# The choice of experts in four pieces at other units, and another order of the experts' first turn

**Trace summary.** How to read it: one execution, slowest core, us unless ns; L and a number is a source line. 1 busy time by engine, 2 the same in 40 slices (tenths; PEclk the granted TensorE clock), 3 DMA queues, 4 the chain that set the end, 5 groups by cost and what they waited for, 6 DMA issues and landing times. The chain is left out here.

```text
span 1686.1 us, 21587 instructions
## 1 busy us (share of the span) xinstructions
PE 1376.3 (82%) x7404; PEld 781.3 (46%) x7404; DVE 1037.7 (62%) x1564; ACT 815.8 (48%) x1130; POOL 588.4 (35%) x462
## 2 busy tenths in 40 slices
PE   4267587887887888774899997988887999999996
PEld 2022132243223324454534344232256888888886
DVE  2377996988698898236372642726466545455546
ACT  3557557745773653212485774767532222222221
POOL 3277786668575655120000000001112323323333
PEclk8576578999898799896999998999898999999998
DMA  5143432433243332000000000000032222223121
GB/s 168 46 140 108 159 133 82 135 122 114 81 151 109 116 125 79 0 20 1 2 1 2 1 2 3 1 2 30 4 115 59 84 87 92 88 60 89 59 62 56
DMA packets 67476, 117.66 MB, mean 70 GB/s; under 512 B 7712, under 2 KB 17184, under 8 KB 67360
## 3 DMA queue, kind: packets, MB, share of 16 engines
q1 hardware_dynamic: 67360, 116.19, 21.2%
HBM read 109.61 MB, written 6.55 MB: 69 GB/s over the span
## 5 line engine op out<-in xcount | busy, mean ns | idle before, releaser
L1242 ACT ACTIVATE probs<-banks 128x1024 f32<-128x1024 f32 (+3 forms) x320 | 269.1, 894 | 150.8 <-PE banks L1488 83.1
L224 POOL TENSOR_TENSOR h<-h,c_rep 128x1024 f32<-128x1024 f32 x128 | 302.3, 2362 | 65.1 <-DVE h L540 57.4
L540 DVE TENSOR_TENSOR_SCAN h<-decay,h_last,banks 128x512 f32<-128x512 f32 x256 | 324.8, 1269 | 0.0
L304 ACT ACTIVATE decay<-decay,a_rep 128x512 f32<-128x512 f32 x256 | 177.3, 717 | 122.5 <-DMA decay<-step_sizes 121.7
L1639 POOL TENSOR_TENSOR e_h_lo<-e_hid,e_h_hi 128x512 fp32r<-128x512 f32 x96 | 124.9, 1301 | 311.3 <-ACT e_h_hi L1666 311.3
L530 DVE TENSOR_TENSOR banks<-banks,b_rep 128x512 f32<-128x512 f32 x256 | 173.8, 679 | 93.0 <-PE banks L700 93.0
L1659 ACT ACTIVATE e_silu<-banks 128x512 f32<-128x512 f32 x96 | 57.4, 597 | 308.9 <-PE banks L1810 308.8
L1485 PE MATMUL banks<-qT,kT 128*128 128x512 bf16 (+3 forms) x640 | 169.8, 364 | 33.3 <-issue 19.7
L1701 DVE TENSOR_TENSOR e_gu<-e_silu,banks 128x512 f32<-128x512 f32 x96 | 66.0, 687 | 183.5 <-PE banks L1810 182.8
L700 PE MATMUL banks<-du_hi,pick 32*128 32x512 f32 x256 | 73.9, 579 | 110.1 <-DVE h L540 88.4
L1498 PE MATMUL banks<-probs,v_pad 128*32 128x512 f32 (+3 forms) x1280 | 153.2, 553 | 0.0
(11 more groups left out here) (253 smaller groups left out, 2707.1 us busy)
## 6 DMA issues: line engine op xcount, KB each, us to landing
decay<-step_sizes SPq DMA_DIRECT2D x256, 256.0 KB
e_c_ring<-routing_weights SPq DMA_DIRECT2D x64, 192.0 KB, 2.9
e_c_ring<-routing_weights SPq DMA_DIRECT2D x64, 128.0 KB, 3.0
step_sizes<-v SPq DMA_DIRECT2D x4, 1024.0 KB, 5.0
e_c_ring<-routing_weights SPq DMA_DIRECT2D x64, 64.0 KB, 2.5
gu_raw<-in_gu_wT_dram SPq DMA_DIRECT2D x4, 768.0 KB, 5.1
e_gu_raw<-in_gu_wT_dram SPq DMA_DIRECT2D x4, 768.0 KB, 5.2
x_tok<-in_x_dram SPq DMA_DIRECT2D x4, 512.0 KB, 7.7
```

Source lines behind the costliest of these rows:

```text
L224: pool.tensor_tensor(h[:, Q % HELD, j:j + 2, :], h[:, Q % HELD, j:j + 2, :], c_rep[:, c % 2:c % 2 + 1, :].broadcast_to([P, 2, CHUNK]), ALU ...
L304: act.activation(decay[:, K % DECAYS, :], decay[:, K % DECAYS, :], ACT.Exp, scale=a_rep[:, column(K)]).then_inc(s_exp, 1)
L540: dve.tensor_tensor_scan(h[:, Q % HELD, j, :], decay[:, K % DECAYS, :], banks[:, U + K % 4, :], h_last[:, column(K)], ALU.mult, ALU.add).t ...
L1242: act.activation(probs[:, u % RING, 2 * hp:2 * hp + 2, off:], banks[:, 2 * (w % 2):2 * (w % 2) + 2, off:], ACT.Exp).then_inc(s_exp, 1)
```

**Old kernel.**

| what | value |
|---|---|
| time, median of 3 runs | 1686.86 us (1684.27 to 1689.63) |
| the profiled execution: its time | 1687.92 us |
| its span in the profile | 1686.1 us |
| TensorE matmuls (PE) busy | 1376.3 us, 82% |
| VectorE (DVE) busy | 1037.7 us, 62% |
| ScalarE (ACT) busy | 815.8 us, 48% |
| GpSimd (POOL) busy | 588.4 us, 35% |
| experts' first matmul begins | 1240.57 us |

**Computes.**

```python
# x: 2048 x 256 float32
x = layernorm(x + state_space(x)); x = layernorm(x + hadamard_mlp(x))
x = layernorm(x + attention(x))              # 16 heads of 16, q, k, v of unit length, causal
...
logits = x @ gate_weight.T                   # 32 experts
probs = softmax(logits)
topv, topi = top_k(probs, 8)
topv = topv / clip(topv.sum(-1), 1e-12)
scaled = topv * layer_alpha
active = scaled >= 0.05
empty = ~any(active)
fallback = arange(8) == argmax(scaled)
active = active | empty & fallback
routing_weights = topv * active
routing_weights = routing_weights / clip(routing_weights.sum(-1), 1e-12)
combine = zeros(T, 32).at[arange(T), topi].add(routing_weights)
for w_gu, w_d, c_e in experts:               # 192 x 256 and 256 x 96 each
    g, u = split(x @ w_gu.T)
    acc = acc + (silu(g) * u) @ w_d.T * c_e
x = layernorm(x + acc)
```

**Patch.** The table of steps gives other units: chunk 0's routing starts earlier, the split of the first experts' weights moves from units 7 and 8 to 18 and 21, `weigh` is cut into `fallback` and `weigh`, and the pieces and transposes lie at other units. Chunk 2's transpose and store move into the experts' first turn. In that turn the blocks come in the order `FIRST`, a pair being (set of weights, chunk), so that chunk 3's block of the first set is the sixth; chunk 3's transpose moves from item 6 to item 10, and the split of the second weights from items 8 and 9 to 1 and 3.

```diff
--- before.py
+++ after.py
@@ -899,12 +899,12 @@
     BLOCKS = [(h, i, kc) for h in range(GH) for i in range(TILES) for kc in range(i // CT + 1)]
     PROJ = TILES // 2
 
-    STEPS = {5: [("moments", 0)], 6: [("norm", 0)], 7: [("weights", 0)], 8: [("weights", 1)], 9: [("features 0", 0)], 10: [("features 1", 0), ("parts", 0)],
-             12: [("logits", 0), ("shift", 0)], 15: [("select", 0), ("active", 0), ("weigh", 0)], 16: [("moments", 1)], 17: [("norm", 1)], 18: [("transpose", 0)],
-             19: [("features 0", 1)], 20: [("features 1", 1), ("parts", 1)], 22: [("logits", 1), ("shift", 1)], 25: [("select", 1), ("active", 1), ("weigh", 1)],
-             27: [("moments", 2)], 28: [("norm", 2)], 29: [("transpose", 1)], 30: [("features 0", 2)], 31: [("features 1", 2), ("parts", 2)],
-             33: [("logits", 2), ("shift", 2)], 36: [("select", 2), ("active", 2)], 37: [("weigh", 2)], 39: [("transpose", 2)]}
-    EXPONENTS = {14: 0, 24: 1, 35: 2}
+    STEPS = {5: [("moments", 0)], 6: [("norm", 0)], 7: [("features 0", 0)], 8: [("features 1", 0), ("parts", 0)], 9: [("logits", 0), ("shift", 0)],
+             12: [("select", 0)], 13: [("active", 0)], 14: [("fallback", 0), ("weigh", 0)], 16: [("moments", 1)], 17: [("norm", 1), ("transpose", 0)],
+             18: [("features 0", 1), ("weights", 0)], 19: [("features 1", 1), ("parts", 1)], 20: [("logits", 1), ("shift", 1)], 21: [("weights", 1)], 23: [("select", 1)],
+             25: [("active", 1)], 26: [("moments", 2)], 27: [("norm", 2), ("fallback", 1)], 28: [("weigh", 1)], 29: [("features 0", 2)], 30: [("features 1", 2), ("parts", 2)],
+             31: [("logits", 2), ("shift", 2)], 33: [("transpose", 1)], 34: [("select", 2)], 35: [("active", 2)], 36: [("fallback", 2)], 37: [("weigh", 2)]}
+    EXPONENTS = {11: 0, 22: 1, 33: 2}
     TURNS = 4 * GH
     F32R = mybir.dt.float32r
     WIDTH = PER * INTER
@@ -1049,7 +1049,7 @@
             if step == "logits":
                 dve.wait_ge(s_logits, c + 1)
                 dve.tensor_copy(pairs[:, c], banks[:, bank, 0:CT * EXPERTS].rearrange("p (i e) -> p i e", e=EXPERTS)).then_inc(s_lgf, 1)
-            if step in ("shift", "select", "active", "weigh"):
+            if step in ("shift", "select", "active", "fallback", "weigh"):
                 choose(dve, step, c)
             if step == "transpose":
                 dve.wait_ge(s_cT, c + 1)
@@ -1094,12 +1094,13 @@
                 link(dve, dve.tensor_tensor(active, active, chosen, ALU.mult))
                 link(dve, dve.tensor_reduce(empty[:], active, AX_X, ALU.max))
                 link(dve, dve.tensor_scalar(empty[:], empty[:], -1.0, 1.0, ALU.mult, ALU.add))
-            if step == "weigh":
+            if step == "fallback":
                 link(dve, dve.scalar_tensor_tensor(key, p_all, sign[:, 0:1], chosen, ALU.mult, ALU.mult))
                 link(dve, dve.tensor_scalar(chosen, chosen, -1.0, BIG, ALU.add, ALU.mult))
                 link(dve, dve.tensor_tensor(key, key, chosen, ALU.add))
                 link(dve, dve.tensor_reduce(mx[:], key, AX_X, ALU.max))
                 link(dve, dve.tensor_tensor(key, key, per_tile(mx[:]), ALU.is_equal))
+            if step == "weigh":
                 link(dve, dve.tensor_tensor(key, key, ramp[:].rearrange("p (o e) -> p o e", o=1).broadcast_to([P, CT, EXPERTS]), ALU.mult))
                 link(dve, dve.tensor_reduce(mx[:], key, AX_X, ALU.max))
                 link(dve, dve.tensor_tensor(key, key, per_tile(mx[:]), ALU.is_equal))
@@ -1129,10 +1130,12 @@
                     pe.wait_ge(s_x3, c + 1)
                     if c:
                         pe.wait_ge(s_lgf, c)
-                    if c in (1, 2):
-                        pe.wait_ge(s_cTf, c)
+                    if c == 1:
+                        pe.wait_ge(s_cTf, 1)
                 elif bank == 7:
                     pe.wait_ge(s_x3f, c * DK + 1)
+                else:
+                    pe.wait_ge(s_cTf, c)
                 for j in range(CT):
                     ins = pe.transpose(banks[:, bank, j * P:(j + 1) * P], x_tok[:, c * CT + j, k * P:(k + 1) * P], ident[:])
                 ins.then_inc(s_x3T, 1)
@@ -1145,7 +1148,7 @@
                 ins.then_inc(s_logits, 1)
             if step == "transpose":
                 pe.wait_ge(s_parts, c + 1)
-                pe.wait_ge(s_lgf, c + 1)
+                pe.wait_ge(s_lgf, 3 if c == 1 else c + 1)
                 pe.transpose(banks[:, bank, 0:P], pairs[:, c].rearrange("p i e -> p (i e)"), ident[:]).then_inc(s_cT, 1)
 
         def root(pool, c):
@@ -1178,7 +1181,7 @@
                 sp.dma_start(ramp[:], io["ramp"]).then_inc(s_load, 16)
                 sp.wait_ge(s_oev, (GROUPS - 1) * CHUNKS + 1 + O_FREE)
                 load_weights(sp, 0, 0, s_raw0)
-                for c in range(CHUNKS - 1):
+                for c in range(CHUNKS - 2):
                     store_routing(sp, c)
 
             @block.gpsimd
@@ -1552,7 +1555,8 @@
         ITEMS = 2 * HALF
         TURNS = ROUNDS // 2
         LAG = 2
-        LOGITS_AT, ROUTED = 3, 6
+        LOGITS_AT, ROUTED = 4, 10
+        FIRST = ((0, 0), (0, 1), (0, 2), (1, 0), (1, 1), (0, 3), (1, 2), (1, 3))
         HELD = 6
         USES = ITEMS // HELD
         with ExitStack() as own:
@@ -1583,13 +1587,19 @@
 
             out_dram = out.rearrange("(i p) d -> p i d", p=P)
 
+            def place(r, m):
+
+                if type(r) is int and r == 0:
+                    return *FIRST[m // BLOCKS], m % BLOCKS
+                return m // HALF, m % HALF // BLOCKS, m % BLOCKS
+
             with nc.Block() as block:
                 @block.sync
                 def _(sp):
                     def load_routing(r, m):
 
-                        b, c, k3 = m // HALF, m % HALF // BLOCKS, m % BLOCKS
-                        if type(r) is int and r == 0 and m < HALF:
+                        b, c, k3 = place(r, m)
+                        if type(r) is int and r == 0:
                             sp.wait_ge(s_routing, 16 * CT * (c + 1))
                         first = k3 * P
                         while first < (k3 + 1) * P:
@@ -1609,8 +1619,8 @@
                                 b = m // HALF
                                 sp.wait_ge(s_split[b], r + 1)
                                 load_weights(sp, r * 2 + 2 + b, b, s_raw[b])
-                            if type(r) is int and r == 0 and m == HALF - BLOCKS - HELD:
-                                store_routing(sp, CHUNKS - 1)
+                            if type(r) is int and r == 0 and m in (0, 5 * BLOCKS - HELD):
+                                store_routing(sp, CHUNKS - 1 if m else CHUNKS - 2)
                             sp.wait_ge(s_hid, r * ITEMS + m + 1)
                             if m + HELD < ITEMS:
                                 load_routing(r, m + HELD)
@@ -1639,7 +1649,7 @@
                             pool.tensor_tensor(h_lo[:, m % (LAG + 1)], hid[:, m % 2], h_hi[:, m % (LAG + 1)].bitcast(F32), ALU.subtract).then_inc(s_hlo, 1)
                             if first and m == 0:
                                 root(pool, CHUNKS - 1)
-                            if first and m == 3:
+                            if first and m == 4:
                                 rest_of_features(pool, CHUNKS - 1)
                             if not first and m > HALF + BLOCKS and m % BLOCKS == 1:
                                 with pool.If(r > TURNS - 2):
@@ -1736,37 +1746,37 @@
                             else:
                                 with dve.If(r < TURNS - 1):
                                     multiply(r + 1, m + LAG - ITEMS)
-                            if first and m == 1:
+                            if first and m == 0:
+                                finish_rows(dve, "transpose", last - 1, 5)
+                            if first and m == 2:
                                 finish_rows(dve, "features 0", last, 4)
-                            if first and m == 2:
                                 finish_rows(dve, "features 1", last, 5)
+                            if first and m == 3:
                                 finish_rows(dve, "parts", last)
                             if first and m == LOGITS_AT:
                                 finish_rows(dve, "logits", last, 4)
                                 finish_rows(dve, "shift", last)
-                            if first and m in (4, 5, 6):
-                                finish_rows(dve, ("select", "active", "weigh")[m - 4], last)
+                            if first and m in (6, 7, 8, 9):
+                                finish_rows(dve, ("select", "active", "fallback", "weigh")[m - 6], last)
                             if first and m == ROUTED:
                                 finish_rows(dve, "transpose", last, 5)
-                            if m == (8 if first else 2):
+                            if m == (1 if first else 2):
                                 split_weights(1, r)
```

(36 more changed lines are left out.)

**Effect.** New time over old: 0.9929, so faster.

The changed kernel takes 1674.37 us (median of 8 runs, 1668.89 to 1677.54) against 1685.16 us of before (8 runs, 1683.45 to 1689.63): ratio 0.9929, 95% interval 0.9916 to 0.9942, so 10.8 us faster. The forecast was 1667 us, 1659 to 1677.

The account below looks back on a forecast made before the run. TensorE was taken to carry the time, stopping only around transposes of routing weights. Returned waits of 17.4 us plus 5 us of clock minus 2 us of new waits gave 20 us: 1667 us, range 1659 to 1677.

Parts of the forecast that it names:

- The choice would stop holding TensorE up: Last head group and experts' first turn: 7.5 of 8.7 us, 7.5 of 8.3 us and all 2.4 us return, 17.4 us.
- Five microseconds of clock: Ahead of and early in the experts: removing most waits returns about half of at most 10 us of clock, 5 us.
- Two microseconds for new waits: Units 25 to 28, items 1 to 3: VectorE's closer work and one remaining bank handover cost an estimated 2 us.
- The delayed store costs nothing: Chunk 2's store behind the experts' first loads: DMA engines empty from 1259 us, first reader item 6; no cost.
- The fear that TensorE would be granted less clock afterwards: Remaining 350 us: busier TensorE gets less clock, 2% is 7 us, part of ending slower at 1694 us; slower 0.03.

**Why the prediction was right in its direction and too large.**

The main cause of the 10.8 us is the experts' first turn: TensorE no longer waits there for the choice of the experts (8.3 us) nor for the second split (2.4 us). With the new first turn alone the kernel took 1677.5 us against 1685.05, 7.5 us faster, and the experts' stage fell from 445.5 to 434.5 us in the trace; with both changes it is 434.2 us. The new last head group on top of it brings 3.2 us by the medians, with intervals that overlap. The forecast was 1667 us, about 20 us faster, put together from 17.4 us of waits and 5 us of clock that would come back, less 2 us for new waits.

Point by point:

- **The choice would stop holding TensorE up: right.** Of 8.7 us of waits for it in the last head group 7.5 were to come back, and 7.6 did (1.1 us are left). Of 8.3 us in the first turn 7.5 were to come back, and all did; so did the 2.4 us of the second split. That TensorE stopped there for nothing else was not so: up to the experts it also waited 5.5 us for ScalarE's `probs`, twelve times, and 2.1 us for a copy of features. The 5.5 us became 3.8 us and stood in no term.
- **Five microseconds of clock: right in the experts, hardly in the head group.** In the experts the clock rose from 0.97 to 0.99 and the same matmuls took 3.3 us less. In the head group it rose only from 0.91 to 0.93, because a stretch of 6.7 us at half clock appeared behind the wait for chunk 0's norm; over 114.4 us that alone is 0.03. The Trainium skill, page "TensorE: Matmul & The Clock Gate", Part 1, says that the array's clock has two states, that the slow one is the default, and that activity releases it; the traces agree, with stretches at 1.00 and at 0.50, the latter about TensorE's waits.
- **Two microseconds for new waits: this is the step that failed.** It was put down to VectorE having more to do close together in units 25 to 28 and items 1 to 3. That was there: 3.1 us for the copy of chunk 2's features, 1.7 us for chunk 2's norm, and in the experts' first turn 1.7 us for GpSimd. What was overlooked is chunk 0. Before, its first transpose of features came three units behind its norm; now it came one unit behind, and TensorE waited 3.1 us for the norm. So the head group's waits for norms and features' copies are 4.8 + 3.1 = 7.9 us against 2.1 us before, and with GpSimd's 1.7 us the term measured 7.5 us instead of 2, with half clock on top. With chunk 0's features two units later and chunk 1's last pieces behind chunk 2's features the kernel took 1663.4 us, 11.0 us less than the changed one, and the head group fell from 114.4 to 103.9 us with the experts unchanged, although TensorE's wait for chunk 0's choice grew from 1.1 to 4.7 us. So two steps at other units were worth about as much as the whole change.
- **The delayed store costs nothing: right.** TensorE and VectorE wait for no routing weights behind the first item. With the transpose and the store back in the head group the kernel took 1674.0 us, the same as the changed one.
- **The fear that TensorE would be granted less clock afterwards: not so in the changed kernel** (0.99 in the experts), but the new head group alone, ahead of the old first turn, made the kernel 3.6 us slower although the group itself was 2.3 us shorter; its experts' matmuls were busy 4.0 us more at a lower clock.

What stays open: the new first turn alone gives -7.5 us and the new last head group alone +3.6 us, together -10.8 us. That 6.9 us come only from both together was laid to chunk 2's transpose; with it and the store put back the median stayed where it was, so it is at most a small part. In the one trace of the new head group alone the loss is clock in the experts, and it lies in two places. At the fourth update of the old first turn this kernel is 2.9 us behind the one before, with the same waits; and the last turn's start took 17.6 instead of 16.0 us for the same matmuls. The second kind of step is chance as far as the traces show: the kernel before has it too, at another turn (the lines are in the last section). Why the first came was not tried apart. Nor is it known why the eight runs of the changed kernel fall into 1668.9 to 1672.8 and 1676.0 to 1677.5 us; only one of them has a trace.

**What to carry to other kernels.**

When a step moves, count what is left between a producer and its consumer. Here the chain of moments, root and norm takes 4.6 us; one unit behind it TensorE waited 3.1 us, with 6.7 us of half clock, and two units later the wait for the norm was gone. The weight split that stood between them before was no cover for TensorE: with the split still away, the two units alone took the wait off, and before, the copy of features queued behind the split, for 2.1 us of TensorE's time. Price every handover of the new order one by one, the ones that the change doesn't mean to touch too, and reckon that a TensorE wait of 2 to 3 us can cost more than its length. Time each half of a two-part change alone: here one half took 7.5 of the 10.8 us off, and the other alone made the kernel 3.6 us slower.

**What the hardware showed that was not expected.**

**The clock behind one and the same wait differs.** The first two lines are the 3.3 us right behind TensorE's wait of 2.45 us for the second split, in the kernel before and with the new last head group alone. The other two are two turn starts of the kernel before, the same 80 matmuls with a wait of 1.9 to 2.0 us for VectorE among them:

```profile
1306.30:1309.60 3.30, 3.30 (x16) 2.75 (x17) 0.12 (x1) 1.12 (x2) 0.40 (x1) 1.00 0.69 182
1304.03:1307.33 3.30, 3.30 (x8) 2.63 (x9) 0.00 (x0) 0.34 (x1) 0.00 (x0) 0.52 0.67 200
1469.40:1487.00 17.60, 15.85 (x80) 13.75 (x81) 6.82 (x10) 3.48 (x7) 3.85 (x3) 0.90 0.15 45
1574.50:1590.50 16.00, 14.32 (x80) 12.60 (x81) 6.83 (x11) 3.56 (x7) 3.86 (x3) 1.00 0.15 49
```

In all eight traced kernels each of these two turn starts takes some 16.0 or some 17.6 us. A difference of 2 or 3 us between two single traces can be this alone.

**Two engines in each other's way.** VectorE's split of the second down weights took 0.95 us before and 3.11 us after, the same instruction on the same data. VectorE, the changed kernel:

```profile
1260.13 1.75 DVE L1703 TENSOR_TENSOR e_gu_lo<-e_gu_raw,e_gu_hi 128x1536 fp32r<-128x1536 f32 x1
1261.80 3.11 DVE L1704 TENSOR_TENSOR e_down_lo<-e_down_raw,e_down_hi 128x768 fp32r<-128x768 f32 x1
```

GpSimd, the changed kernel:

```profile
1260.29 3.81 POOL L1162 TENSOR_TENSOR xT_lo<-xT,xT_hi 128x1024 fp32r<-128x1024 f32 x1 [1.23 <-DVE xT_hi L1040]
1268.03 1.26 POOL L1649 TENSOR_TENSOR e_h_lo<-e_hid,e_h_hi 128x512 fp32r<-128x512 f32 x1 [3.93 <-ACT e_h_hi L1676]
```

VectorE, the kernel before, where GpSimd had nothing to run at the time, and GpSimd's subtraction there, with VectorE's split far from it:

```profile
1303.63 1.75 DVE L1693 TENSOR_TENSOR e_gu_lo<-e_gu_raw,e_gu_hi 128x1536 fp32r<-128x1536 f32 x1
1305.30 0.95 DVE L1694 TENSOR_TENSOR e_down_lo<-e_down_raw,e_down_hi 128x768 fp32r<-128x768 f32 x1
1263.20 2.38 POOL L1159 TENSOR_TENSOR xT_lo<-xT,xT_hi 128x1024 fp32r<-128x1024 f32 x1 [1.96 <-DVE xT_hi L1040]
```

The early split now lies over GpSimd's subtraction for the last chunk's features, and both are stretched: GpSimd's from 2.38 to 3.81 us, VectorE's by 2.2 us. The next items of the experts come late behind it, and TensorE waits 1.4 us for GpSimd's `e_h_lo`. The page "SBUF — State Buffer" of the Trainium skill, section "SBUF: two separate sides", says that a VectorE instruction with two SBUF inputs and a GpSimd instruction that reads SBUF share a pair of ports as an exclusive lock, the later one blocked for the whole instruction. The trace agrees, if each span is read as waiting and work together: GpSimd's 3.81 us are 1.4 us more than its 2.38 us, and VectorE's first subtraction ran on for 1.6 us after GpSimd's began; VectorE's second one is 2.2 us longer, and GpSimd's ran on for 2.3 us after it began. With the new first turn alone the two overlap as well and take 3.81 and 3.11 us; with the new last head group alone they lie apart and take 2.40 and 0.94 us.
